# Keeping batch 0 of A and V on the chip between the two stages of the first cross-attention layer

### What does this kernel compute?

```python
q = (layernorm(x) @ Wq).reshape(B, 512, 16, 128)       # 16 heads
k = (ctx @ Wk).reshape(B, 64, 8, 128)                  # 8 key heads, each used by 2 heads
v = (ctx @ Wv).reshape(B, 64, 8, 128)
scores = einsum("bhtd,bhsd->bhts", q, k) / sqrt(128)   # masked over s
out = einsum("bhts,bhsd->bhtd", softmax(scores), v)
x = x + out.reshape(B, 512, 2048) @ Wo
x = x + mixture_of_experts(layernorm(x))
# then a second layer of the same kind, with normed q and k
```

### What was edited?

In layer 0, batch 0 of A and V is written from PSUM directly to `a_raw` and `v_raw`, the buffers that `attend` reads. ScalarE's copy of a unit becomes two: batch 0 (256 elements per partition) to `a_raw`, batches 1 to 3 (768) to `a_st`. For every even head, VectorE copies batch 0 of V (64 partitions x 512) to the lower partitions of `v_raw`, ahead of the copy of all batches to `v_st`, which stays as it was; for every odd head, a transfer moves batch 0 from `v_st` to the upper partitions of `v_raw`, one of 128 KB for each pair of heads. Batch 0's stores of both tensors are left out, and so are its loads in `attend`: their semaphores are counted up. The second layer is unchanged.

```diff
@@ -99,7 +99,7 @@
     return pe.matmul(out, lo_w, hi_x, start=False, stop=stop)
 
 
-def prep(nc, tag, kv_heads, ctx_t, wk, wv, wq_t, wo, gq, gk, mask, a_d, v_d, early):
+def prep(nc, tag, kv_heads, ctx_t, wk, wv, wq_t, wo, gq, gk, mask, a_d, v_d, early, kept=None):
 
 
     normed = gq is not None
@@ -154,6 +154,8 @@
         s_vstored = [sem(f"vstored{i}") for i in range(2)]
 
         STORES = 16 * B * 2
+        STORED = range(0 if kept is None else 1, B)
+        A_STORES = 16 * len(STORED) * 2
         wk_v = wk.rearrange("(c p) n -> p c n", p=P)
         wv_v = wv.rearrange("(c p) n -> p c n", p=P)
         wq_v = wq_t.rearrange("(h d) n -> d h n", d=DH)
@@ -194,7 +196,10 @@
                 for half in range(2):
                     heads = slice(half * HG // 2, (half + 1) * HG // 2)
                     sp.wait_ge(s_vcopy, HG * g + heads.stop + 1)
-                    for b in range(B):
+                    if kept is not None:
+                        sp.dma_start(kept[1][S:P, (g * HG + heads.start) // 2], v_st[0:S, par, 0, heads.start + 1]
+                                     ).then_inc(s_vstored[par], 16)
+                    for b in STORED:
                         sp.dma_start(v_d[b, bass.ds(g * HG + heads.start, HG // 2)].rearrange("h s n -> s h n"),
                                      v_st[(b % 2) * S:(b % 2 + 1) * S, par, b // 2, heads]).then_inc(
                                          s_vstored[par], 16)
@@ -271,7 +276,7 @@
         def _(act):
             act.sem_inc(s_acopy, 1)
             for par in range(2):
-                act.sem_inc(s_astored[par], STORES)
+                act.sem_inc(s_astored[par], A_STORES)
 
             def squares(g):
 
@@ -290,14 +295,17 @@
             def a_copies(g, par, some):
                 for u in some:
                     act.wait_ge(s_aunit, HG * g + u + 1)
-                    act.activation(a_st[:, par, :, :, u * S:(u + 1) * S],
-                                   unit_ps[:, 1, :].rearrange("p (c b s) -> p c b s", c=KC, b=B),
+                    unit = unit_ps[:, 1, :].rearrange("p (c b s) -> p c b s", c=KC, b=B)
+                    if kept is not None:
+                        h = g * HG + u
+                        act.activation(kept[0][:, :, h * S:(h + 1) * S], unit[:, :, 0], ACT.Copy)
+                    act.activation(a_st[:, par, :, STORED.start:, u * S:(u + 1) * S], unit[:, :, STORED.start:],
                                    ACT.Copy).then_inc(s_acopy, 1)
 
             def stores(g, par, half):
                 heads = half * HG // 2
                 act.wait_ge(s_acopy, HG * g + heads + HG // 2 + 1)
-                for b in range(B):
+                for b in STORED:
                     act.dma_start(a_d[b].rearrange("p (c n) -> p c n", c=KC)[
                         :, :, bass.ds((g * HG + heads) * S, HG // 2 * S)],
                                   a_st[:, par, :, b, heads * S:(heads + HG // 2) * S]).then_inc(s_astored[par], 16)
@@ -305,7 +313,7 @@
             def step(g, par, i, last):
                 if last:
                     squares(g + 1)
-                act.wait_ge(s_astored[par], STORES * (i + 1))
+                act.wait_ge(s_astored[par], A_STORES * (i + 1))
                 a_copies(g, par, range(1))
                 if last:
                     roots(g + 1)
@@ -319,7 +327,7 @@
             roots(0)
             groups(act, step)
             for par in range(2):
-                act.wait_ge(s_astored[par], STORES * (NG // 2 + 1))
+                act.wait_ge(s_astored[par], A_STORES * (NG // 2 + 1))
 
         @block.vector
         def _(dve):
@@ -363,6 +371,9 @@
             def v_copies(g, par, some):
                 for u in some:
                     dve.wait_ge(s_vunit, HG * g + u + 1)
+                    if kept is not None and u % 2 == 0:
+                        dve.tensor_scalar(kept[1][0:S, (g * HG + u) // 2], unit_ps[0:S, 0, 0:D], maskcol[0:S, 0:1],
+                                          None, ALU.mult)
                     dve.tensor_tensor(v_st[:, par, :, u, :], unit_ps[:, 0, :].rearrange("p (a n) -> p a n", a=2),
                                       maskcol[:].unsqueeze(2).to_broadcast([P, 2, D]), ALU.mult).then_inc(s_vcopy, 1)
 
@@ -426,7 +437,7 @@
 
 
 def attend(nc, tag, x, s_x, a_raw, v_raw, s_wqraw, x_in, x_out, xn_out, a_d, v_d, mask, ident, s_ident,
-           zero_rows=None):
+           zero_rows=None, kept=False):
 
 
 
@@ -553,10 +564,13 @@
                 sp.dma_start(mask_u8[:], mask.rearrange("(o b) s -> o (b s)", o=1)).then_inc(s_mask, 16)
             if normed:
                 sp.wait_ge(s_wqlo[0], 2)
-            load_a(0)
-            if normed:
+                load_a(0)
                 sp.wait_ge(s_wqlo[1], 2)
-            load_v(0)
+                load_v(0)
+            if kept:
+                for i in range(PARTS):
+                    sp.sem_inc(s_araw[i], 16)
+                    sp.sem_inc(s_vraw[i], 16)
 
             def step(t, j, b, left):
                 if left >= 4 and not (isinstance(t, int) and t == 0):
@@ -1859,10 +1873,12 @@
                         if layer == 0:
                             sp.dma_start(ident[:], ins["ident"]).then_inc(s_ident, 16)
                     prep(nc, f"p{layer}", 8 * (layer + 1), ins["ctx_t"], w("wk"), w("wv"), w("wq_t"), w("wo"), gq, gk,
-                         mask, a_d, v_d, early)
+                         mask, a_d, v_d, early,
+                         kept=None if layer else (a_raw[:].rearrange("p (c n) -> p c n", c=KC),
+                                                  v_raw[:].rearrange("p (q n) -> p q n", q=NQ)))
                     attend(nc, f"t{layer}", tiles_x, s_x, a_raw, v_raw, s_wqraw, x_in,
                            x_att, xn_d, a_d, v_d, mask, ident, s_ident,
-                           zero_rows=sorted_d if layer == 0 else None)
+                           zero_rows=sorted_d if layer == 0 else None, kept=layer == 0)
                 feed_forward(nc, f"m{layer}", x_att, x_mid, x_out, xn_d, w("gate_t"), sorted_d, y_d,
                              w("gu"), w("dn"), ident, s_ident)
 
```

### What did one profiled run look like?

The page is one execution under the profiler, slowest core; times in us unless marked ns, Lnnn a source line. Parts: engine busy times, 40 slices in busy tenths (PEclk is TensorE's granted clock), DMA queues, the critical chain, the costliest instruction groups (busy, mean ns, idle before and its releaser), DMA issues. The chain is left out here.

```text
span 1954.3 us, 27930 instructions
## 1 busy us (share of the span) xinstructions
PE 1750.8 (90%) x9014; PEld 1518.2 (78%) x9014; DVE 1227.4 (63%) x1819; ACT 864.3 (44%) x1407; POOL 706.2 (36%) x493
## 2 busy tenths in 40 slices
PE   7859999699889999956958999999869988999996
PEld 5547877699779999954637888888769987999995
DVE  2269996335369899763646555555333536989976
ACT  1223331223269999711223232323122326999971
POOL 0033432100645555460006353534210064555545
PEclk9979999899989999987979999999889998999997
DMA  8965541677922232388862313130067792223238
GB/s 280 279 216 173 188 167 65 237 267 251 342 97 77 83 124 77 120 307 288 250 179 83 124 38 123 40 110 27 22 236 262 254 345 96 77 84 124 76 116 310
DMA packets 187781, 323.30 MB, mean 165 GB/s; under 512 B 16578, under 2 KB 68418, under 8 KB 185346
## 3 DMA queue, kind: packets, MB, share of 16 engines
q1 hardware_dynamic: 123874, 235.15, 34.9%
q10 hardware_dynamic: 53088, 51.92, 8.9%
q0 software_dynamic: 10688, 34.61, 5.0%
HBM read 201.82 MB, written 119.80 MB: 165 GB/s over the span
## 5 line engine op out<-in xcount | busy, mean ns | idle before, releaser
L1777 POOL TENSOR_TENSOR m_gu_lo<-m_w_gu,m_gu_hi 128x704 fp32r<-128x704 f32 x168 | 295.4, 1759 | 470.5 <-ACT m_gu_hi L1493 470.1
L97 PE MATMUL m_gu_ps<-m_gu_hi,m_xT 128*128 128x352 f32 (+1 forms) x1136 | 381.7, 336 | 6.7 <-POOL m_gu_lo L1777 6.7
L98 PE MATMUL m_gu_ps<-m_gu_lo,m_xT 128*128 128x352 f32 (+1 forms) x1136 | 370.0, 326 | 0.0
L99 PE MATMUL m_gu_ps<-m_gu_hi,m_xT_lo 128*128 128x352 f32 (+1 forms) x1136 | 369.7, 325 | 0.0
L1493 ACT ACTIVATE m_gu_hi<-m_w_gu 128x704 fp32r (+1 forms) x336 | 265.4, 792 | 67.6 <-PE m_gu_ps L99 54.3
L1585 DVE TENSOR_TENSOR m_gu_lo<-m_w_gu,m_gu_hi 128x704 fp32r<-128x704 f32 x168 | 228.7, 1362 | 68.1 <-ACT m_gu_hi L1493 67.9
L97 PEld LDWEIGHTS m_gu_ps<-m_gu_hi,m_xT 128*128 128x128 f32 x1136 | 216.6, 191 | 12.9 <-issue 7.4
L98 PEld LDWEIGHTS m_gu_ps<-m_gu_lo,m_xT 128*128 128x128 f32 x1136 | 216.9, 191 | 5.5
L99 PEld LDWEIGHTS m_gu_ps<-m_gu_hi,m_xT_lo 128*128 128x128 f32 x1136 | 216.1, 190 | 0.0
L97 PE MATMUL m_y_ps<-m_d_hi,m_hT 128*128 128x512 f32 x426 | 170.6, 401 | 16.7 <-DVE m_hT_lo L1603 16.7
L99 PE MATMUL m_y_ps<-m_d_hi,m_hT_lo 128*128 128x512 f32 x426 | 169.0, 397 | 0.0
(11 more groups left out here) (175 smaller groups left out, 3466.4 us busy)
## 6 DMA issues: line engine op xcount, KB each, us to landing
m_w_gu<-in_gu SPq DMA_DIRECT2D x18, 1408.0 KB, 7.3
expert_rows<-m_y SPq DMA_DIRECT2D x78, 256.0 KB, 2.0
m_src<-sorted_rows ACTq DMA_DIRECT2D x74, 256.0 KB, 2.7
v<-p_v_st SPq DMA_DIRECT2D x64, 256.0 KB, 4.2
a<-p_a_st ACTq DMA_DIRECT2D x64, 256.0 KB, 5.4
a_raw<-a SPq DMA_DIRECT2D x32, 512.0 KB, 6.3
v_raw<-v SPq DMA_DIRECT2D x32, 512.0 KB, 7.9
m_res<-x SPq DMA_DIRECT2D x64, 256.0 KB, 4.4
```

Source lines behind the costliest of these rows:

```text
L97: pe.matmul(out, hi_w, hi_x, start=start, stop=False)
L98: pe.matmul(out, hi_w, lo_x, start=False, stop=False)
L99: return pe.matmul(out, lo_w, hi_x, start=False, stop=stop)
L1777: pool.tensor_tensor(gu_lo[:, c, :, 0:F], raw_gu(e, c), gu_hi[:, c, :, 0:F].bitcast(F32), ALU.subtract).then_inc(s_gulo[0], 1)
```

### How long did it take before?

| what | value |
|---|---|
| median of 3 runs | 1951.51 us (1947.87 to 1952.15) |
| the profiled execution's own time | 1956.03 us |
| its span in the profile | 1954.3 us |
| PE (TensorE matmul) busy | 1750.8 us, 90% |
| DVE (VectorE) busy | 1227.4 us, 63% |
| ACT (ScalarE) busy | 864.3 us, 44% |
| POOL (GpSimd) busy | 706.2 us, 36% |
| stores of A, `a<-p_a_st`, both layers | x64, 256.0 KB each, 5.4 us from issue to landing |
| stores of V, `v<-p_v_st`, both layers | x64, 256.0 KB each, 4.2 us |
| loads `a_raw<-a`, both layers | x32, 512.0 KB each, 6.3 us |
| loads `v_raw<-v`, both layers | x32, 512.0 KB each, 7.9 us |
| last transfer of `prep` issued, layer 0 | 97.18 us from the span's start |
| first instruction of `attend`, layer 0 | 104.06 us |

### What did the forecast say?

It took the first prep to be bound by TensorE and ScalarE alternating over half of unit_ps, with mid-group stores on the path. Gains of 2, 1.2 and 1 us summed to 4.2 us: 1947.3 us, between 1943.0 and 1951.0.

### What happened to the run time?

Change in run time: -0.29%.

With the change the kernel takes 1947.85 us (median of 12 runs, 1944.06 to 1952.52) against 1954.54 us for the kernel before on the same chip. The ratio is 0.9971, with a 95% interval from 0.9959 to 0.9984: by the ratio 5.7 us less, between 3.1 and 8.0. The ratio is taken from fast runs alone; one of the 12 runs of the kernel before took 3981.37 us. The medians are 6.7 us apart.

A forecast was written before the change was run, and what follows sets the result against it.

The forecast's parts named there:

- The price of a store: First layer's prep, mid-group: ScalarE issuing three stores of four was estimated to save 1.2 to 1.4 us per group.
- The gain of the four groups: First layer's prep: each group gains about 0.5 us after the added copies, and four gain 2 us.
- the sum of a group: One prep group: 1.2 to 1.4 us less for stores, against added ScalarE and VectorE copies, gains about 0.5 us.
- The clock: TensorE's granted clock in the first layer's prep: the prediction has no term for it.
- The added copies: Prep: ScalarE's split costs about 0.18 us, three times per group; VectorE's extra copy about 0.69 us, 0.4 on the path.
- The end of the prep: Last four stores take 3.10 us to issue; a quarter less and a shorter landing give about 1.2 us.
- The attention's start: Waits of 2.17 us (ScalarE) and 1.50 us (VectorE) go, but splits start together; 1 us gain counted.
- The way to the other side: Prep: store issue does not shrink, copies fall on the path: 1957.0 us; slower by over 0.2% at 0.08.
- Nothing behind takes it back: After the attention's start: the 4.2 us gain stays, because each stage starts when the one before ends.

### Why was the prediction right in its direction and time, and wrong in its terms?

The main cause: ScalarE issues three stores of A instead of four in the middle of each group of the first prep, and so comes back sooner to the PSUM buffer that TensorE waits for. In this prep TensorE's weight loads waited 15.0 us for ScalarE before and 6.1 us after, its matmuls 9.3 and 1.3 us. With batch 0 of A alone kept on the chip, and V stored and loaded as before, the kernel took 0.9976 of the time before (0.9962 to 0.9990); with batch 0 of V alone kept 1.0000 (0.9984 to 1.0017); the whole change gave 0.9971 (0.9959 to 0.9984), 5.7 us less. The prediction named this wait and this mechanism, and forecast 4.2 us less, at 1947.3 us; 1947.85 was measured. Its terms, one by one:

- **The price of a store: right.** It put 1.2 to 1.4 us for one store less in mid-group. The mid-group issues took 4.97 and 5.11 us on the mean in two traces of the kernel before, and 3.58, 3.72 and 4.09 in three traces with the changed prep: 5.04 against 3.80, 1.2 us less. What the fourth store's issue is made of, bytes or a fixed cost, no run separates.
- **The gain of the four groups: too small.** It put 2 us. From the first unit's value matmul to the end of the last unit's matmuls the prep took 76.40 and 75.60 us in two traces of the kernel before (76.00 on the mean), and 69.22, 69.62 and 71.38 us in three traces with the changed prep (70.07): 5.9 us less. The step that failed is the sum of a group, 1.2 to 1.4 us for the store less 0.54 us for ScalarE's split copies and 0.4 us for VectorE's added copy. These numbers give under 0.5 us a group and under 2 us in all, which it rounded up; and it is too small in two places, the clock and the copies.
- **The clock, a term put at nothing.** TensorE's granted clock was taken as constant. Behind waits of 2.15 to 2.87 us for ScalarE it fell to 0.50, which is 1.2 GHz of its two levels 1.2 and 2.4, once in one trace of before and twice in the other; in none of the five traces in which A's batch 0 was kept or the waits were filled did a stretch before the last matmuls show less than 1.00. From the start of the last unit's A matmuls to the next group's first A matmul took 5.23 us with a fall (76.02 to 81.25) and 3.55 us after the change (71.62 to 75.17): about 1.7 us each, so 2.5 us on the mean of the two traces.
- **The added copies: priced too high.** What is left of the 5.9 us, 3.4 us, is above 2 still. The store's price was right, so the added copies cost less than was held against them, 0.9 us in a group. ScalarE's two copies of a unit take 1.09 us together (51.27 to 52.36) against 1.02 us for the one before: 0.07 us more and not 0.18. And VectorE's copy in the second half of a group falls into the wait for ScalarE. An estimate from TensorE's starts, which follow each other by 1.72 us where nothing holds it up (39.84 to 41.56), the clock's share taken off: from the third unit's A matmuls to the end of the group it lost 9.4 us in the four groups before and 4.9 after, 4.5 us less and so nearly the price of the stores; in the rest of the stretch it lost 1.9 us before and 2.9 after, 1.0 us more, and 1.6 us with A's half alone, which has no copies of VectorE's. This second part is a difference of traces that differ by 2.2 us among themselves, and is not shown beyond that.
- **The clock's share is read from the traces, not isolated.** Six idle-filling matmuls in each group of the kernel before kept the clock at full speed and left the time as it was (1.0003, from 0.9988 to 1.0019), but they also lengthen groups, and the kernel with V's half alone kept full speed without them after a wait of 2.65 us.
- **The end of the prep: wrong.** The prediction counted 1.2 us, a quarter of the last four stores' 3.10 us of issue and a shorter landing. Three stores took 2.82 us, 0.3 less and not 0.8, and from the end of their issue to the attention's first instruction it took 4.0 us instead of 3.8 (93.33 to 97.35, 100.28 to 104.06). From the last matmul to that instruction it is 7.99 us instead of 7.97: nothing was gained. What sets the landing here stays open.
- **The attention's start: wrong in its sign.** The prediction counted 1 us gained, for loads no longer waited for. With the change the first reduction over the scores came 23.47 us after the attention's first instruction, before 22.74; with only the loads put back into the changed kernel 22.53. The loads' wait had kept GpSimd off VectorE: with A at hand GpSimd starts its splits as VectorE normalises the second tile, which then takes 2.56 us instead of 0.55. In one execution with GpSimd held until that normalisation was done it took 0.55 us again and the start 21.99 us. The prediction had seen that the two engines would meet, and priced only the splits.
- **The way to the other side did not come.** It had 1957.0 us, with all eight VectorE copies and the split copies on the path and no shorter issue; the issue did get shorter, by 1.2 us a group, and the copies cost about 1 us outside the wait for ScalarE.
- **"Nothing behind takes it back": held.** GpSimd's first operation in the first feed-forward stage came at 355.6 us instead of 361.5, 5.9 us sooner, and the ratio of the times gives 5.7.

So the time was met by luck: a term that was too small (2 for 5.9) and two that were too large (1.2 for 0, 1 for -0.7) stood against each other. The forecast of 1947.3 us also starts from 1951.51 us, the median of three runs of the kernel before; twelve gave 1954.54.

On VectorE and GpSimd, the Trainium skill's page "SBUF — State Buffer", section "Who interferes with whom", says that the two share one pair of SBUF ports, which one instruction holds as a whole while the other is blocked, and that a VectorE instruction with at most one SBUF input outside its two-port modes is not touched. The trace agrees: the normalisation went from 0.55 to 2.56 us beside GpSimd's splits, while the split of x, which reads one operand from PSUM, took 0.68 us (at 111.60) amid two GpSimd splits that ran from 107.33 to 113.91 us, in the execution with GpSimd held back, and 0.69 us before (at 108.93).

On stores, the Trainium skill's page "Perfetto Trace Analysis", section 'What "DMA-bound" means', takes the issuing engine's window for the making of descriptors and not for the moving of data. The trace agrees in part: moving less of V (batch 0 kept on the chip) did not shorten the issue of A's stores (5.19 us for four against 4.97). But issues of one shape took from 0.54 to 3.20 us, and no run here shows why.

### What carries over to other kernels?

When an engine both empties a buffer and issues transfers, price a store by the time that the issue takes on that engine, and look at who waits for the buffer; the traffic of a tensor on another queue may be worth nothing. Keeping a tensor on the chip pays through the store that is no longer issued on the critical engine (A: 4.7 us), while the same thing for V, whose stores SyncE issues, gave nothing that could be measured (1.0000, 0.9984 to 1.0017) and cost copies on VectorE. Before counting a removed load as a gain, see which engine it had held back, and what that engine will collide with when it starts sooner.

### What did the runs show of the hardware that was not expected?

The issue of one store of A, always 128 partitions and 256 KB, took between 0.54 and 3.20 us of ScalarE's queue (issues of the kernel before; ns min/median/max, first and last start us):

```profile
L301 ACTq DMA_DIRECT2D a<-p_a_st x64: 541/1018/3198, 28.8 to 1009.7; - x64
```

TensorE's granted clock fell to half behind idle stretches of 2.15, 2.64 and 2.87 us, and not behind others of 2.26 and 2.65 us in the same place of the program; each fall cost 1.6 to 1.7 us. What decides it stays open.
